# Sixteen result places and copied destinations in a two-layer graph and expert kernel, with layer 1 begun beside layer 0's last give-backs

## The diff under test

There are 16 places for results (`ye`) where there were 8; in layer 0 they lie in `dif`, a new buffer and the two `x3` buffers. VectorE copies a tile's destinations into a buffer of their own (`dest`), so that a row place is free when the tile's result has been evacuated; there are 8 row places where there were 12. The results of layer 1's first two batches are loaded after layer 0's last row tile has been asked for, when 47 tiles are back; the wait for all tiles stands before batch 5's results. Layer 1's second adjacency is loaded in eighths, three beside the last tiles and five behind the last of them. VectorE's first normalisations of layer 1 go into the last five tiles, 12 steps a tile. In layer 1 TensorE turns tiles 0 and 1 and multiplies tile 0 ahead of the last batch's ranks. In layer 0 a batch's rows are copied before the second half of `hT` is evacuated.

```diff
 EARLY = EARLY_B * NODES * TOPK // TILE - E
 CLEAR = EARLY + (EARLY_B * NODES * TOPK - EARLY * TILE + E * (TILE - 1)) // TILE
 LATE = NTILES - EARLY
-NEXT_HI, NEXT_B1, NEXT_X, NEXT_LN = 39, 51, 59, 66
-XRING, BESIDE = 4, (3, 5)
+LASTS_AT, ADJ_FREE = CLEAR + 12, 5
+NEXT_HI, NEXT_B1, NEXT_X, NEXT_LN = 39, 51, 66, 69
+XRING, BESIDE = 4, (3, 12)
 WRING = 4
-ZRING, YRING = 12, 8
+ZRING, YRING = 8, 16
 assert EARLY % 8 == 0 and EARLY <= EARLY_B * NODES * TOPK // TILE - (E - 1)
...
         zrb = sb("zrb", [P, ZRING, HALVES, ROW])
+        dest = sb("dest", [P, YRING, HALVES], u32)
+        yeb = sb("yeb", [P, 1024])
...
-                self.ye = [a.rearrange("p (s f) -> p s f", s=HALVES) for a in
-                           [piece(6144 + 256 * i, 6400 + 256 * i) for i in range(4)]
-                           + [alias(dif, 256 * i, 256 * i + 256) for i in range(4)]]
-                self.zTe = [piece(7168 + 256 * i, 7424 + 256 * i) for i in range(2)]
+                quarters = lambda a: [a[:, 256 * i:256 * i + 256].rearrange("p (s f) -> p s f", s=HALVES) for i in range(4)]
+                in_x3 = [alias(a, 0, 1024) for a in x3] if l == 0 else [piece(6144, 7168), n1T[:, :]]
+                in_dif = quarters(alias(dif, 0, 1024))
+                self.ye = in_dif[:3] + quarters(yeb[:, :]) + quarters(in_x3[0]) + quarters(in_x3[1]) + in_dif[3:]
+                at = 7168 if l else 4096
+                self.zTe = [piece(at + 256 * i, at + 256 * i + 256) for i in range(2)]
                 if l == 1:
                     self.zTe = [a.bitcast(f16) for a in self.zTe]
-                self.yT = [piece(7680 + 256 * i, 7936 + 256 * i) for i in range(2)]
+                self.yT = [piece(at + 512 + 256 * i, at + 768 + 256 * i) for i in range(2)]
...
             def load_x(l, b):
                 load_rows(l, b)
                 if l == 1:
+                    if b == EARLY_B:
+                        tiles_back(0, NTILES)
                     load_results(b, 0)
                     load_results(b, 1)
...
@@ -368,8 +375,8 @@
                     sp.wait_ge(s, 16 * (NB // 2))
 
             def tiles_back(l, n):
-                for i in range(n - ZRING, n):
-                    sp.wait_ge(y_st[i % ZRING], back(l, i))
+                for i in range(n - YRING, n):
...
@@ -388,11 +395,7 @@
                     load_x(0, 1)
                     load_adj(0, 0)
                     load_x(0, 2)
-                else:
-                    load_results(2, 0)
-                    load_results(2, 1)
-                    tiles_back(0, NTILES)
-                load_adj(l, 1)
...
-                    if i == CLEAR + ZRING:
+                    if l == 1 and i == LASTS_AT:
                         tiles_back(l, CLEAR)
                     if i % 8 == 0:
                         row = numbers(start, i, ZROWS - TILE, mybir.EngineType.SP)
                     if i >= ZRING:
-                        sp.wait_ge(y_st[i % ZRING], back(l, i - ZRING))
+                        sp.wait_ge(y.y_done, i - ZRING + 1)
...
                         if 0 <= k < 2 * T and k % 2 == 0:
-                            load_first_adj(k // 2)
+                            load_eighth(0, k // 2)
                         if k == 1:
                             x3_all_stored(0)
                         if 0 <= k < 2 * XRING - 2 and k % 2 == 1:
                             load_rows(1, k // 2)
-                        if i in (CLEAR + ZRING, CLEAR + ZRING + 1):
-                            load_results(0, i - CLEAR - ZRING)
-                        if i in (NEXT_X + 6, NEXT_X + 7):
-                            load_results(1, i - NEXT_X - 6)
+                        if ADJ_FREE <= i - NTILES + T:
+                            load_eighth(1, i - NTILES + T)
...
+                        k = i - LASTS_AT
                         if 0 <= k < 2 * EARLY_B:
                             load_last(*divmod(k, 2))
+                if l == 0:
+                    tiles_back(0, CLEAR)
+                    for b in range(2):
+                        load_results(b, 0)
+                        load_results(b, 1)
+                    sp.wait_ge(y.y_ps, NTILES)
+                    for t in range(ADJ_FREE):
+                        load_eighth(1, t)
+                    load_results(2, 0)
+                    load_results(2, 1)
...
+            def z_evac(i):
+                y = LY[1]
+                act.wait_ge(y.zt_ready, i + 1)
+                if i >= 2:
+                    act.wait_ge(y.hps, CH[1] // 2 * (i - 1))
+                act.activation(stage[1].zTe[i % 2], zt_ps[1][i % 2], ACT.Copy).then_inc(y.zt_done, 1)
...
+                if l == 1:
+                    z_evac(0)
+                    z_evac(1)
...
-                    if l == 1 and i < NTILES - 1:
+                    if l == 1 and 0 < i < NTILES - 1:
...
                         pe.wait_ge(y.acc_done, 2 * b - 1 + hf)
                     if t % 2 == 0 and hf == 0:
-                        pe.wait_ge(y.adj_in[j][t // 2], 16 * (b // 2) + (32 if l == 1 and j == 0 else 16))
+                        pe.wait_ge(y.adj_in[j][t // 2], 16 * (b // 2) + (32 if l == 1 else 16))
...
                 ranks(l, NB - 2)
                 hp_rows(l, NB - 1, (1, 2))
-                ranks(l, NB - 1)
...
                 turn(0)
                 pe.wait_ge(y.cmb, CMB_ALL[l] * NB)
                 e = []
+                if l == 1:
+                    e += numbers(owner, 0, E - 1, mybir.EngineType.PE)
+                    turn(1)
+                    up(0, e[0])
+                    ranks(1, NB - 1)
+                else:
+                    ranks(0, NB - 1)
                 for i in range(NTILES):
                     if i == EARLY:
                         pe.wait_ge(s_late, 3 * (l + 1))
-                    if l == 1 and i % 8 == 0:
+                    if l == 1 and i % 8 == 0 and i > 0:
                         e += numbers(owner, i, E - 1, mybir.EngineType.PE)
-                    if i < NTILES - 1:
+                    if i < NTILES - 1 and (i > 0 or l == 0):
                         turn(i + 1)
-                    up(i, e[i] if l else None)
+                    if i > 0 or l == 0:
+                        up(i, e[i] if l else None)
...
                             dve.wait_ge(y.x3_stored[j], 16 * (b // 2))
+                        elif l == 1:
+                            for i in range(7 + 4 * b, 11 + 4 * b):
+                                dve.wait_ge(y_st[i], back(0, NTILES - YRING + (i - NTILES) % YRING))
...
                           *([first_tables(l)] if b - 2 == EARLY_B - 1 else []))
+                    if l == 0:
+                        write(rows(b - 1))
                     hT_evac(b, 1)
-                    write(rows(b - 1))
+                    if l == 1:
+                        write(rows(b - 1))
...
 
                     dve.wait_ge(y.y_ps, i + 1)
                     if i >= YRING:
-                        dve.wait_ge(y_st[(i - YRING) % ZRING], back(l, i - YRING))
+                        dve.wait_ge(y_st[i % YRING], back(l, i - YRING))
+                    if l == 0 and i in (7, 11):
+                        dve.wait_ge(y.x3_stored[i // 11], 16 * (NB // 2))
+                    V.tensor_copy(dest[:, i % YRING, :], zr[i % ZRING][:, :, D].bitcast(u32))
                     for s in range(HALVES):
                         ins = V.tensor_scalar(buf.ye[i % YRING][:, s, :], y_ps[:, s * P:s * P + P],
                                               zr[i % ZRING][:, s, D + 1:D + 2], None, ALU.mult)
...
                     for s in range(HALVES):
                         pool.indirect_dma_start(
                             out=yq[l],
-                            out_offset=bass.IndirectOffsetOnAxis(ap=zr[i % ZRING][:, s, D:D + 1].bitcast(u32), axis=0),
-                            in_=stage[l].ye[i % YRING][:, s, :], in_offset=None).then_inc(y_st[i % ZRING], 16)
+                            out_offset=bass.IndirectOffsetOnAxis(ap=dest[:, i % YRING, s:s + 1], axis=0),
+                            in_=stage[l].ye[i % YRING][:, s, :], in_offset=None).then_inc(y_st[i % YRING], 16)
```

More of the change, by code:

```diff
@@ L249, in moe_gnn, with uses @@
         LY = [Layer(0), Layer(1)]
-        zr_in, y_st = [sem(f"zr_in{i}") for i in range(ZRING)], [sem(f"y_st{i}") for i in range(ZRING)]
+        zr_in, y_st = [sem(f"zr_in{i}") for i in range(ZRING)], [sem(f"y_st{i}") for i in range(YRING)]
         f_x, f_y = sem("f_x"), [sem(f"f_y{i}") for i in range(len(ylast))]
         f_sum, f_out = sem("f_sum"), sem("f_out")
-        def uses(l, i):
-            return l * len(range(i % ZRING, NTILES, ZRING)) + i // ZRING + 1
+        def uses(l, i, ring):
+            return l * len(range(i % ring, NTILES, ring)) + i // ring + 1
         def back(l, i):
-            return 32 * uses(l, i)
+            return 32 * uses(l, i, YRING)
         def arrived(l, i):
-            return 16 * uses(l, i)
+            return 16 * uses(l, i, ZRING)
         def sent(b):
```

(18 more changed lines are left out.)

## The computation

```python
# x: (8, 1024, 128), adj: (8, 1024, 1024)
x = x + _L0_gnn_ref(_layernorm(x), adj, ...)
x = x + _L0_ffn_ref(_layernorm(x), ...)      # 8 experts, top 2, hidden 256
x = x + _L1_gnn_ref(_layernorm(x), adj, ...)
x = x + _L1_ffn_ref(_layernorm(x), ...)      # 8 experts, top 2, hidden 512
...
# graph part, layer 1
h = jnp.einsum('bni,oi->bno', seq, W) + b
h = jnp.einsum('bnm,bmo->bno', adj, h)
return jnp.where(h > 0, h, alpha * h)
...
# expert part
top_vals, top_idx = jax.lax.top_k(logits, K)
w = jax.nn.softmax(top_vals, axis=-1)
for e in range(E):
    h = jax.nn.gelu(jnp.einsum('bsd,dh->bsh', xn, W1[e]) + b1[e], approximate=False)
    y_e = jnp.einsum('bsh,hd->bsd', h, W2[e]) + b2[e]
    y = y + y_e * w_full[..., e, None]
```

## Baseline

| what | value |
|---|---|
| time, median of 3 | 875.86 us (874.41 to 876.17) |
| profiled execution, its own time | 876.54 us |
| span of the trace | 874.4 us |
| busy: PE, DVE, POOL, ACT | 83%, 72%, 64%, 58% |
| chain that ended last, by engine | PE 43%, POOL 23%, DVE 10%, issue 10%, DMA 7%, ACT 6% |
| largest lines of the chain | POOL zq L1428 15%, PE L722 11%, PE L841 9%, PE L860 9%, POOL yq L1439 8% |

### Profiler output for the unedited kernel

How to read it: one execution, slowest core, us unless ns; L and a number is a source line. 1 busy time by engine, 2 the same in 40 slices (tenths; PEclk the granted TensorE clock), 3 DMA queues, 4 the chain that set the end, 5 groups by cost and what they waited for, 6 DMA issues and landing times.

```text
span 874.4 us, 16136 instructions
## 1 busy us (share of the span) xinstructions
PE 723.2 (83%) x4348; PEld 527.1 (60%) x4348; DVE 626.1 (72%) x2207; ACT 511.2 (58%) x1168; POOL 562.4 (64%) x544
## 2 busy tenths in 40 slices
PE   4899888892958899897899998973959999999950
PEld 3545444451746778786555544532858999999940
DVE  5477777688824446366578899888947888888875
ACT  2255555426736778677624445635747888888830
POOL 0007666667777777777504677777777877777870
PEclk9999999995879999999999999995989999999985
DMA  9549777624125577884397998752114454537627
GB/s 367 226 160 377 289 284 262 259 85 133 50 71 156 157 214 212 258 252 152 114 410 282 365 355 316 268 148 78 45 59 119 132 161 135 168 114 217 194 95 294
DMA packets 97669, 175.61 MB, mean 201 GB/s; under 512 B 14064, under 2 KB 60144, under 8 KB 97584
## 3 DMA queue, kind: packets, MB, share of 16 engines
q1 hardware_dynamic: 79152, 134.71, 46.3%
q0 software_dynamic: 17280, 35.69, 11.6%
q10 hardware_dynamic: 1152, 4.19, 1.2%
HBM read 122.30 MB, written 52.23 MB: 200 GB/s over the span
## 4 chain that ended last, share of the span: by engine, by line
PE 43%; POOL 23%; DVE 10%; issue 10%; DMA 7%; ACT 6%; SPq 0%; POOLq 0%; DVEq 0%; ACTq 0%
POOL zq L1428 15%; PE bank L722 11%; PE bank L841 9%; PE bank L860 9%; POOL yq L1439 8%; PE bank L706 3%; ACT dif L533 2%; ACT n L483 2%; PE bank L870 2%; DMA yq<-dif,zrb 2%; DMA zrb<-zq 2%; PE bank L838 2%; PE bank L691 2%; PE bank L822 2%; PE bank L855 1%
## 5 line engine op out<-in xcount | busy, mean ns | idle before, releaser
L1428 POOL DMA_INDIRECT zq<-zrow,idx x256 | 259.2, 1012 | 205.2 <-DVE idx L1136 126.8
L722 PE MATMUL bank<-adj,h 128*128 128x512 f32 x512 | 240.9, 611 | 1.1 <-DVE h L1069 1.1
L1439 POOL DMA_INDIRECT yq<-adj,zrb x144 | 152.6, 1060 | 43.9 <-issue 39.6
L1439 POOL DMA_INDIRECT yq<-dif,zrb x140 | 150.4, 1074 | 42.7 <-issue 40.2
L722 PEld LDWEIGHTS bank<-adj,h 128*128 128x128 f32 x512 | 94.7, 197 | 91.9 <-issue 90.3
L619 ACT ACTIVATE adj<-bank,b1tab 128x256 f32<-128x256 f32 x284 | 111.6, 475 | 5.9 <-PE bank L841 3.9
L841 PE MATMUL bank<-adj,wmem 128*128 128x256 f16 x852 | 108.4, 279 | 1.2 <-ACT adj L639 1.2
L860 PE MATMUL bank<-adj,wmem 128*128 128x256 f16 x852 | 105.7, 274 | 0.0
L627 ACT ACTIVATE adj<-bank,params 128x256 f32<-128x256 f32 x142 | 67.3, 474 | 56.3 <-PE bank L860 41.6
L1367 DVE TENSOR_TENSOR adj<-adj 128x512 f16<-128x512 f32 x142 | 91.4, 685 | 0.0
L619 ACT ACTIVATE adj<-bank,params 128x256 f32<-128x256 f32 x142 | 59.5, 470 | 51.8 <-PE bank L838 51.2
(11 more groups left out here) (213 smaller groups left out, 1076.4 us busy)
## 6 DMA issues: line engine op xcount, KB each, us to landing
adj<-in_adj_dram SPq DMA_DIRECT2D x60, 1024.0 KB, 10.3
zrb<-zq SPq DMA_DIRECT2D x142, 130.0 KB, 3.1
yin<-yq SPq DMA_DIRECT2D x18, 512.0 KB
xs<-x SPq DMA_DIRECT2D x16, 512.0 KB, 7.7
xin<-xs SPq DMA_DIRECT2D x12, 512.0 KB
adj<-yq SPq DMA_DIRECT2D x10, 512.0 KB, 5.0
xin<-in_x_dram SPq DMA_DIRECT2D x8, 512.0 KB, 8.1
zq<-zrow,idx POOLq DMA_INDIRECT x256, 3.6
```

The lines of the kernel that those rows point to most:

```text
L722: ins = pe.matmul(acc[hf][:, :], h[j][:, t, 0:D], adjs[(b + l) % 2][:, t, 512 * hf:512 * hf + 512], start=(t == 0), stop=(t == T - 1))
L1428: pool.indirect_dma_start(out=zq[l], out_offset=bass.IndirectOffsetOnAxis(ap=idx[b % 2][:, t, k:k + 1], axis=0), in_=zrow[b % 2][:, t, k, ...
L1439: pool.indirect_dma_start(out=yq[l], out_offset=bass.IndirectOffsetOnAxis(ap=zr[i % ZRING][:, s, D:D + 1].bitcast(u32), axis=0), in_=stage ...
```

## Forecast, written ahead of the run

The prediction took GpSimd's queue to bound the kernel's second half: 875.86 less 20.2 us for layer 1's earlier start and 2 us for a less disturbed queue at the end gives 853.7, forecast as 854 us, range 845 to 864.

## Measured

The edit saved 2.3% of the run time.

The changed kernel takes 854.76 us (median of 4, 853.46 to 857.04); the kernel before took 875.13 us beside it (872.70 to 876.17). The ratio is 0.9769 with a 95% interval of 0.9744 to 0.9794, so it is faster by about 20.4 us. The profiled execution of the changed kernel has a span of 855.1 us (its own time is 857.04 us, the slowest of the four), that of before 874.4 us.

The account below looks back on a forecast made before the run.

Parts of the forecast that it names:

- GpSimd is the bound: Second half, from 249.4 us: GpSimd's give-backs take 1.264 us apiece, so layer 0's 142 end near 429 us however fast TensorE is.
- Eight tiles, 20.2 us: End of layer 0: TensorE's last tile waits for tile 54, not 62; 16 transfers, so layer 1's aggregation starts 20.2 us earlier.
- Two us less at the end: End of layer 1, where GpSimd ends last: 2 us counted as gain for a less disturbed queue.
- The copied destinations are off the path: VectorE, per tile: copying the destinations costs a small operation, off the path; no time counted.
- The early turns: Layer 1, near 646 us: with the freed row buffers they remove TensorE's stall, but GpSimd ends last there.
- The strongest way to a slower kernel: Layer 1: VectorE's denser work or early turns slow 142 give-backs by 0.16 us each, losing 22.7 us; about 876 to 877.

## Review

### Why the prediction was right, and where its steps were not

The forecast was 854 us, from 20.2 us for sixteen result places and 2 us for a less disturbed queue at the end; measured were 854.76. The size of the whole is right, and so is its ground, that GpSimd's queue carries the second half and that the hole in it between the layers shrinks. The sum inside is not right: one term was too large and tied to the wrong wait, one was left out and one had the wrong sign. That the total comes out within 1 us is in part luck, as these errors cancel.

**The main cause.** The gain of 20.4 us comes from the sixteen result places, the larger part, and from layer 0's row order: with only the places put back to eight the changed kernel took 869.80 us, 15.0 more, with only the row order put back 860.35, 5.6 more. These runs were timed later than the changed kernel. By their ratios to the kernel before beside them, 0.9922 and 0.9815 against 0.9769, the places bring 13.4 and the rows 4.0 us; within the traces, from layer 0's first give-back to the end of the span, the places bring (866.0 - 243.08) - (855.1 - 243.84) = 11.7 us. So the places are worth 12 to 15 us and the rows 4 to 6. With sixteen places layer 1 begins earlier beside layer 0's last give-backs, and GpSimd's idle hole between layer 0's last give-back and layer 1's first send fell from 40.6 to 25.2 us. It is 33.6 us with twelve places and 41.9 with eight, and with twelve the time is 861.19, so the effect follows the number of places.

**GpSimd is the bound: right.** Layer 0's last give-back moved only 2.5 us (428.91 to 426.37) though TensorE could run eight tiles further ahead. In layer 1 TensorE's wait of 8.86 us for a row load beside the first give-backs is gone (its row before stands below), and the give-backs still took 210.0 us from the first to the last.

```profile
652.01 0.61 PE L822 MATMUL bank<-ident,zrb 128*128 128x128 f16 x4 [8.86 <-DMA zrb<-zq]
```

**Eight tiles, 20.2 us: the right kind of delay at the wrong wait, and mis-sized.** The forecast let the evacuation of layer 0's last tile wait for tile 62 before and for tile 54 after. In neither trace do the last evacuations wait for a place: those at 396 to 400 us of the changed kernel do not, and the last one before waits for TensorE:

```profile
422.97 0.61 DVE L1376 TENSOR_SCALAR dif<-bank,zrb 128x128 f32<-128x128 f32 x2 [2.34 <-PE bank L870]
```

What the places move is the load of batch 0's results: SyncE's queue, which works in order, asks for it behind the last row tile, that one is asked for when tile 62 is evacuated, and this needs the place of tile 54 with eight places and of tile 46 with sixteen. It is again eight tiles, and in the changed kernel the load stands at 388.84 us with eight places and at 370.66 with sixteen. (The kernel before asked for these results already at 373.51 us, ahead of its last row tiles, and for the second half of batch 1's at 392.15; the late load is part of the change's own order.) But between the load and the aggregation lie a second load, the additions and the last tiles: they took 35.2 us with eight places and 38.5 with sixteen, so that the aggregation moved 14.9 us. The term of 20.2 us measured 12 to 15.

**Layer 0's row order: left out.** The change also copies a batch's rows before the second half of `hT` is evacuated. The forecast priced it at nothing. A batch of layer 0 takes 22.3 us so, and 23.7 to 23.9 with the rows behind. GpSimd's first give-back comes earlier, and since GpSimd is the bound from there on, the gain passes through: 5.6 us in the changed kernel, and with this part alone the kernel before went from 876.78 to 868.25 us. VectorE's own work does not get shorter by it: with the rows first and with the rows behind it reaches the next batch's `hT` at the same time, 94.18 and 94.17 us in the rows of two runs that had begun the batch alike (the kernel before with only the rows moved first, and the changed kernel with only the rows put back). What differs is TensorE. With the rows first it waits 1.11 us for `hT` and later 1.81 for ScalarE, and its granted clock stays at 1.00; with the rows behind it waits 0.21 and then 2.71 us in one piece, resumes at the same time (93.64 and 93.63), and its granted clock falls to 0.50 from 94 to 96 us, the lower of its levels of 1.2 and 2.4 GHz. VectorE's next batch of masks (`M`), which follows TensorE's aggregation, then starts at 104.80 and at 106.12 us. These are the rows, first with the rows first, then with the rows behind (the second line of each is the window 94 to 96, busy us and instructions of PE, PE's weight loads, DVE, ACT and POOL, granted clock, DMA share, GB/s):

```profile
93.64 0.66 PE L691 MATMUL bank<-params,n 128*128 128x128 f32 x4 [1.81 <-ACT n L483]
94.00:96.00 2.00, 2.00 (x9) 0.99 (x8) 1.68 (x9) 0.67 (x2) 1.44 (x1) 1.00 1.04 418
104.80 0.23 DVE L1114 TENSOR_TENSOR M<-oh 128x64 f16<-128x64 f32 x1
```

```profile
93.63 1.12 PE L704 MATMUL bank<-params,n 128*128 128x128 f32 x4 [2.71 <-ACT n L494]
94.00:96.00 2.00, 2.00 (x6) 1.21 (x5) 1.70 (x9) 0.65 (x2) 1.44 (x2) 0.50 1.04 420
106.12 0.26 DVE L1134 TENSOR_TENSOR M<-oh 128x64 f16<-128x64 f32 x1
```

So the 1.3 us of a batch arise after TensorE's wait, beside the lower clock: a group of four aggregation products takes 2.80 us there and 1.88 at the full clock. In every trace with the rows first the granted clock was 1.00 from 80 to 160 us, and in both with the rows behind it was lower there, 0.91 to 0.99 in windows of 20 us.

**Two us less at the end: wrong sign.** The forecast counted on a less disturbed queue, but layer 1's give-backs took 2.8 us longer from the first to the last. The transfers themselves are longer, 168.1 us in sum against 165.2. Undisturbed a give-back takes 0.96 us, beside running expert tiles mostly 1.19 to 1.26; under 1.0 us took 39 of the 142 before and 27 after. The first eight ran undisturbed before, while TensorE's wait for a row load held up VectorE too, and after only the first one.

**The copied destinations are off the path: as a cost not contradicted, but they are what lets the places work.** They free a row place at the evacuation. With sixteen result places and the eight row places held until the give-back had landed, the kernel took 913.04 us.

**The early turns.** With layer 1's last ranks put back ahead of TensorE's first turns the changed kernel took 852.94 us, 1.8 less with overlapping times: no gain shows, and the forecast had counted none.

**The strongest way to a slower kernel** that the forecast named would have needed layer 1's 142 give-backs to slow by 0.16 us each; they slowed by 2.8/142 = 0.02.

### What to carry to other kernels

Where one in-order queue is the bound, look for its longest hole and for what the instruction that ends the hole waits for, back through every other in-order queue: here a ring of results set when another queue got round to a load. Count each reordering in a diff on its own, also in stages that the title doesn't name, since a microsecond per batch ahead of the bound queue passes through to the end. A reordering on one engine can work through the clock of another: here TensorE's waits of 0.21 and 2.71 us in a batch became 1.11 and 1.81, and its granted clock stayed at 1.00. A deeper ring needs the other places of its stage to be freed as early: here sixteen result places with the inputs held took 913.04 us, with the inputs freed 854.76.

### What the runs showed of the hardware

GpSimd's indirect transfers take longer beside VectorE's work though no data ties them. In the changed kernel the same give-back takes 0.96 us in layer 0's expert part and mostly 1.22 to 1.24 beside layer 1's tiles, where VectorE casts the hidden values to half precision (line 1390) and forms their remainders (line 1393):

```profile
299.51 0.96 POOL L1468 DMA_INDIRECT yq<-yeb,dest  x1 [0.30 <-issue]
```

```profile
682.28 0.75 DVE L1390 CAST adj<-adj 128x512 f16<-128x512 f32 x2
682.31 1.21 POOL L1468 DMA_INDIRECT yq<-dif,dest  x1 [0.30 <-issue]
682.95 1.28 DVE L1393 TENSOR_TENSOR adj<-adj 128x512 f16<-128x512 f32 x2
```

What counts is what VectorE is doing when the give-back starts, as two more pairs of rows show. The first give-back starts 0.16 us ahead of a cast and takes 0.96 us, the second starts 0.09 us after an addition has begun and takes 1.96:

```profile
764.98 0.96 POOL L1468 DMA_INDIRECT yq<-n1T,dest  x1 [0.30 <-issue]
765.14 0.43 DVE L1390 CAST adj<-adj 128x512 f16<-128x512 f32 x1
```

```profile
825.06 1.21 DVE L1446 TENSOR_TENSOR xin<-xin,adj 128x1024 f32<-128x1024 f32 x1
825.15 1.96 POOL L1468 DMA_INDIRECT yq<-yeb,dest  x1 [0.30 <-issue]
```

The addition ends at 826.27 and the give-back 0.84 us later. If a give-back that starts while VectorE runs an operation that reads none of TensorE's banks is taken to end 0.84 us after that operation, and never to take less than 0.96, this meets the measured duration within 0.06 us in 138 of layer 1's 142 give-backs in the changed kernel and in 141 before. The 0.84 is fitted to these rows, and where a row holds several operations the duration of one is estimated: 0.43 us for a cast, 0.68 for a remainder, equal parts otherwise.

The Trainium skill, "SBUF — State Buffer", section "SBUF: two separate sides", says that GpSimd cannot write the descriptors of its transfers while VectorE runs an operation that holds the port pair which both share. The rows agree with that in kind; no run changed VectorE's operations alone, so that the ports are the reason is an explanation that fits and not one that is shown.
